# One transformer layer: transposed projections, stacks filled by DMA, score steps of four heads on 64-row tiles

**Profiler page.** How to read it: one execution, slowest core, us unless ns; L and a number is a source line. 1 busy time by engine, 2 the same in 40 slices (tenths; PEclk the granted TensorE clock), 3 DMA queues, 4 the chain that set the end, 5 groups by cost and what they waited for, 6 DMA issues and landing times.

```text
span 376.8 us, 6131 instructions
## 1 busy us (share of the span) xinstructions
PE 362.8 (96%) x2267; PEld 281.0 (75%) x2288; DVE 221.3 (59%) x462; ACT 173.1 (46%) x313; POOL 87.4 (23%) x74
## 2 busy tenths in 40 slices
PE   7998999999999999999999999999999999999993
PEld 4886866677766766667777788888888888888882
DVE  3778676777447685753558755434533543456666
ACT  5567435566345756693443443224343432223332
POOL 9715320000011001594000132244443223000000
PEclk9999999999999999999999999999999999999997
DMA  7500000000000095000000052222012200001012
GB/s 260 201 0 0 2 4 6 0 5 2 5 0 5 0 312 198 6 3 3 2 0 0 2 169 86 83 83 81 26 60 83 83 0 0 2 0 50 36 56 83
DMA packets 8921, 18.82 MB, mean 50 GB/s; under 512 B 960, under 2 KB 2240, under 8 KB 8896
## 3 DMA queue, kind: packets, MB, share of 16 engines
q1 hardware_dynamic: 7328, 15.34, 11.7%
q10 hardware_dynamic: 1568, 3.15, 2.5%
HBM read 16.12 MB, written 2.10 MB: 48 GB/s over the span
## 4 chain that ended last, share of the span: by engine, by line
PE 90%; DVE 4%; DMA 2%; ACT 1%; issue 1%; SPq 1%; DVEq 0%
PE bank L385 80%; PE bank L434 5%; PE bank L523 3%; DMA wqkv_raw<-w_qkv 1%; DMA QT<-max_rows 1%; PE bank L542 1%; PE bank L568 1%; DVE qkv_rows L903 1%; SPq L271 1%; PE bank L479 0%; DVE stats L1091 0%; DVE y L1089 0%; DVE neg_max L925 0%; DVE mag L1037 0%; DVE q_int L1086 0%
## 5 line engine op out<-in xcount | busy, mean ns | idle before, releaser
L385 PE MATMUL bank<-x1T_hi,gate_up_hi 128*128 128x512 f32 x176 | 68.7, 390 | 0.6 <-issue 0.6
L385 PE MATMUL bank<-x1T_hi,gate_up_lo 128*128 128x512 f32 x176 | 68.5, 389 | 0.0
L385 PE MATMUL bank<-x1T_lo,gate_up_hi 128*128 128x512 f32 x176 | 68.5, 389 | 0.0
L751 ACT ACTIVATE probs<-bank 128x512 f32<-128x512 f32 x96 | 50.4, 598 | 38.7 <-PE bank L385 38.6
L1048 DVE TENSOR_TENSOR val<-silu_g,bank 128x512 f32<-128x512 f32 x22 | 15.1, 687 | 60.1 <-PE bank L385 58.1
L385 PE MATMUL bank<-QT,KT 128*128 128x256 f32 (+1 forms) x128 | 44.4, 419 | 0.5 <-DMA QT<-max_rows 0.5
L933 DVE TENSOR_REDUCE neg_max<-bank 128x2 f32<-128x512 f32 x64 | 40.9, 678 | 2.3 <-PE bank L385 2.3
L364 POOL TENSOR_TENSOR gate_up_lo<-gate_up_raw,gate_up_hi 128x1024 fp32r<-128x1024 f32 x11 | 27.2, 2482 | 63.2 <-ACT gate_up_hi L762 63.2
L833 ACT ACTIVATE sign<-val 128x512 bf16<-128x512 f32 x22 | 13.9, 631 | 60.2 <-DVE val L1048 60.2
L385 PE MATMUL bank<-KT,QT 128*128 128x512 f32 (+1 forms) x128 | 39.6, 409 | 1.3 <-DVE qkv_rows L903 1.3
L385 PEld LDWEIGHTS bank<-x1T_hi,gate_up_hi 128*128 128x128 f32 x176 | 33.0, 188 | 7.6 <-issue 1.0
(11 more groups left out here) (109 smaller groups left out, 641.6 us busy)
## 6 DMA issues: line engine op xcount, KB each, us to landing
gate_up_raw<-w_gate_up SPq DMA_DIRECT2D x11, 512.0 KB, 3.5
w_down_raw<-w_down SPq DMA_DIRECT2D x11, 256.0 KB, 3.8
x<-x_tok ACTq DMA_DIRECT2D x1, 2048.0 KB, 12.5
out<-y SPq DMA_DIRECT2D x8, 256.0 KB, 2.0
wqkv_raw<-w_qkv SPq DMA_DIRECT2D x4, 384.0 KB, 5.0
xT_raw<-xT SPq DMA_DIRECT2D x1, 1024.0 KB, 4.9
wo_raw<-w_o ACTq DMA_DIRECT2D x1, 1024.0 KB, 5.2
xT_raw<-xT SPq DMA_DIRECT2D x4, 128.0 KB, 5.1
```

The costliest lines, as they stand in the source:

```text
L385: return nc.tensor.matmul(out, lhsT, rhs, start=start, stop=stop, skip_group_check=shared)
L751: nc.scalar.activation(dst, src, ACT.Exp, scale=SCALE).then_inc(exp_done, 1)
```

**Starting point.**

| | before |
|---|---|
| time, median of 3 | 379.08 us (379.03 to 380.14) |
| profiled execution | span 376.8 us |
| PE busy | 362.8 us (96%) |
| DVE busy | 221.3 us (59%) |
| ACT busy | 173.1 us (46%) |
| POOL busy | 87.4 us (23%) |
| chain that ended last | PE 90%, DVE 4%, DMA 2% |
| granted TensorE clock | 1.00 in every stretch up to 300 us, 0.97 in the last |

**Task.**

```python
q = (x @ Wq + bq).reshape(b, t, 32, 16).transpose(0, 2, 1, 3)
k = (x @ Wk + bk).reshape(b, t, 8, 16).transpose(0, 2, 1, 3)   # v likewise; k and v repeated 4 times
scores = einsum('bhqd,bhkd->bhqk', q, k) / 4 + triu(-inf, k=1)
out = einsum('bhqk,bhkd->bhqd', softmax(scores), v).reshape(b, t, 512) @ Wo + bo
x = layernorm(x + out)
inter = silu(x / 128 @ w_gate.T) * (x / 128 @ w_up.T)          # 1376 wide
inter_q = trunc(clip(inter * 128, -128, 127))
x = layernorm(x + trunc(clip(inter_q @ w_down.T * 128, -128, 127)))
```

**Change tried.**

- The projections are transposed: weights stationary, 512 tokens moving, so the bank holds 128 rows (head and dimension) by 512 tokens. ACT adds the bias and writes the high part, DVE the low part; both go to DRAM, and DMAs read them back into rows of QT and KT with a stride of four partitions. The transposes of the stacks are gone; the values are transposed (four 128x128 for each half).
- KT and QT hold two groups of key heads, rows 0 to 63 and rows 64 to 127. A score matmul takes 64 rows, and matmuls of the upper and the lower rows alternate. A step still has four query heads, two of each of two key heads; there are still 32 steps.
- The mask on the scores with keys on the partitions is gone; POOL sets the masked probabilities to zero after the exponential (`select`, 128x1024). The other mask stays on TensorE.
- The output is not transposed and not divided by step. Once for each batch the sums are gathered by DMA, inverted, sent through DRAM and spread over the partitions by DMA, and the output is multiplied on DVE; it is then already the stationary operand of the output projection.
- Projections of the second half and output projections of the first three batches are spread between the steps, six matmuls at a time (`filler`); the last batch's come behind the loop.

```diff
-            def transpose_stacks(tt): ...
-                        last = nc.tensor.transpose(bank[ring(tt)[j % 3]][:, k * P:(k + 1) * P], src, identity[:, :])
...
+            def qkv(hf, m, c, o):
+                cols = slice(m * P, (m + 1) * P)
+                mm(o, wh[:, c, cols], xh[hf][:, c, :], c == 0, False)
+                mm(o, wh[:, c, cols], xl[hf][:, c, :], False, False)
+                last = mm(o, wl[:, c, cols], xh[hf][:, c, :], False, c == C - 1)
...
-                    mm(bank[3 + a][:, :], KT[:, a, g, bh * T:bh * T + P], q, True, False, True)
-                    mm(bank[3 + a][:, :].rearrange("p (h c q) -> p h c q", h=2, c=2)[:, :, 0, :], identity_bf[:, :],
-                       early_queries[:, 0:2, :], False, True, True).then_inc(st_done, 1)
...
+            def score(s, h, i, late):
+                b, gp, rp = at(s)
+                b0, low, up = score_banks(s)
+                rows = slice(64 * h, 64 * h + 64)
+                q = QT[rows, 4 * gp + 2 * rp + i, b % 2 * T + late * P:b % 2 * T + (late + 1) * P]
+                k = KT[rows, gp, b * T:b * T + (late + 1) * P]
...
+            def weight(s, h, late):
+                b, gp, rp = at(s)
+                rows = slice(64 * h, 64 * h + 64)
+                idx = 4 * gp + 2 * rp
+                k = KT[rows, gp, b * T + late * P:b * T + (late + 1) * P]
+                q = QT[rows, idx:idx + 2, b % 2 * T + late * P:b % 2 * T + T]
...
+            def scores_and_weights(s, e):
+                pe.wait_ge(max0, s)
+                mask0(s)
+                pe.wait_ge(max_in, 64 * (e // UNIT + 1))
+                score(s, 1, 0, 0)
+                weight(e, 0, 0).then_inc(st_low, 1)
+                score(s, 1, 1, 0).then_inc(up_early, 1)
+                weight(e, 1, 1).then_inc(up_late, 1)
+                pe.wait_ge(up_early, s + 1)
+                score(s, 0, 0, 0)
+                weight(e, 1, 0).then_inc(st_up, 1)
+                score(s, 0, 1, 0).then_inc(s0_done, 1)
+                pe.wait_ge(up_late, e + 1)
+                weight(e, 0, 1).then_inc(st_late, 1)
...
+            def scores_late(s):
+                for h in range(2):
+                    pe.wait_ge((max_low, max_up)[h], s)
+                    mask1(s, h)
+                for i in range(2):
+                    low = score(s, 0, i, 1)
+                    up = score(s, 1, i, 1)
...
+            def select(e):
+                p = probs[:, e % 3, 0:2].rearrange("p b j q -> p (b j) q")
+                pool.wait_ge(exp_done, 3 * (e + 1))
+                nc.gpsimd.affine_select(out=p, in_=p, compare_op=ALU.is_ge, fill=0.0, base=0,
+                                        pattern=[[0, 2 * REP], [1, P]], channel_multiplier=-1).then_inc(masked, 1)
...
+            def stage(hf, m):
+                sp.dma_start(qk_dram[hf, m, 0], st_hi[:, m, :].bitcast(F32)).then_inc(staged[m], 16)
+                sp.dma_start(qk_dram[hf, m, 1], st_lo[:, m, :].bitcast(F32)).then_inc(staged[m], 16)
+            def stack_queries(hf, gp, cols, src, done):
+                for row, part in enumerate((0, 0, 1)):
+                    sp.dma_start(QT[row:P:4, 4 * gp:4 * gp + 4, cols].bitcast(F32),
+                                 staged_rows(hf, 1 + gp, part)[:, :, src]).then_inc(done, 16)
+            def gather_o(b):
+                sp.wait_ge(o_out, KV * (b + 1))
+                sp.dma_start(sums[:, :], o_cols[1:P:32, b % 2, :, :, :]).then_inc(sums_in, 16)
+                for rp in range(2):
+                    sp.dma_start(o_raw[64 * rp:64 * rp + 64, :, :], o_cols[0:P:2, b % 2, rp, :, :]).then_inc(o_in, 16)
+            def keep_inverse(b):
+                sp.dma_start(rs_dram[b].rearrange("j (e x) -> (j e) x", x=64), inv_sums[:, :]).then_inc(inv_out, 16)
+            def spread_inverse(b):
+                for rp in range(2):
+                    sp.dma_start(rec[64 * rp:64 * rp + 64, :, :].rearrange("p g n -> p (g n)"),
+                                 rs_dram[b][:, rp * GP * T:(rp + 1) * GP * T].unsqueeze(1).to_broadcast([REP, HD, GP * T])
+                                 ).then_inc(inv_in, 16)
...
+            def normalise_o(b):
+                nc.vector.tensor_tensor(o_n[:, :, :], o_raw[:, :, :], rec[:, :, :], ALU.mult).then_inc(o_norm, 1)
```

More of the change, by code:

```diff
@@ L44, in layer @@
     HD = 16
-    H = D // HD
-    KV = (w_qkv.shape[1] - D) // 2 // HD
-    REP = H // KV
+    KV = 8
+    REP = 4
     NB = N // T
@@ L56, in layer @@
     UH = UNIT * REP
[L57 to L61, removed]
+    MT = 6
+    V_TILE = MT - 1
+    HD2 = 2 * HD
+    MAX_ROWS = (3, 35)
+    LAG2, LAGV, LAGW = 7, 9, 22
+    LOOP = STEPS + LAGV
     SCALE = float(HD) ** -0.5
-    assert REP == 4 and C == 4 and T == 2 * P and QKV == 768
     ctx = ExitStack()
@@ L89, in layer @@
         zeros = keep("zeros", [P, BANK], BF16)
-        def in_turn(stack):
-            return lambda name, shape, dt: stack.enter_context(nc.sbuf_tensor(name, shape, dt))
+        sums = keep("sums", [P, 64], F32)
+        inv_sums = keep("inv_sums", [P, 64], F32)
         with ExitStack() as first:
             sb = in_turn(first)
[L96 to L122, removed]
@@ L141, in layer @@
-            q_int = sb("q_int", [P, 2, BANK], BF16)
-            guh = sb("gate_up_hi", [P, 2, 2, C, P], F32R)
-            gul = sb("gate_up_lo", [P, 2, 2, C, P], F32R)
+        QT = keep("QT", [P, 4 * GP, HALF], F32R)
+        KT = keep("KT", [P, GP, N], F32R)
+        probs = keep("probs", [P, 3, 3, REP, P], F32)
+        v_ones = keep("v_ones", [P, TT, KV, 2 * HD], F32)
+        max_rows = keep("max_rows", [UH, 2, 2, T], F32R)
+        with ExitStack() as first:
+            sb = in_turn(first)
+            xh = [sb(f"xT{k}_hi", [P, C, HALF], F32R) for k in range(1)]
+            xl = [sb(f"xT{k}_lo", [P, C, HALF], F32R) for k in range(1)]
+            xh.append(sb("xT1_hi", [P, C, HALF], F32R))
+            xl.append(sb("xT1_lo", [P, C, HALF], F32R))
+            vT = sb("vT", [P, HALF], F32)
+            w_raw = sb("wqkv_raw", [P, C, MT * P], F32)
+            x_raw = sb("xT_raw", [P, 2, C, HALF], F32)
@@ new lines, in layer @@
+        with ExitStack() as second:
+            sb = in_turn(second)
+            o_cols = sb("o_cols", [P, 2, 2, GP, T], F32)
+            wo_raw = sb("wo_raw", [P, C, D], F32)
+            woh = sb("wo_hi", [P, C, D], F32R)
+            wol = sb("wo_lo", [P, C, D], F32R)
+            o_raw = sb("o_raw", [P, GP, T], F32)
+            rec = sb("rec", [P, GP, T], F32)
+            o_n = sb("o_n", [P, GP, T], F32)
+            oh = sb("oT_hi", [P, GP, T], F32R)
+            ol = sb("oT_lo", [P, GP, T], F32R)
@@ L181, in layer, with by_dimension, raw_parts, tile_parts @@
         dve_step = sem("dve_step")
[L184 to L210, removed]
-        def at(s):
[L213 to L224, removed]
+        def by_dimension(cols, heads):
+            if heads:
+                return cols.rearrange("p (e r d) -> p e d r", r=REP, d=HD)
+            return cols.rearrange("p (g h d) -> p h d g", h=2, d=HD)
+        def raw_parts(w):
+            return by_dimension(w[:, D:D + P], False), by_dimension(w[:, 0:D], True), w[:, D + P:MT * P]
+        def tile_parts(w):
+            return (w[:, 0:P].rearrange("p (h d g) -> p h d g", h=2, d=HD),
+                    w[:, P:P + D].rearrange("p (e d r) -> p e d r", d=HD, r=REP), w[:, P + D:MT * P])
+        H1_DONE = {2: 1, 3: 3, 4: 5, 5: 7}
+        def h1_bank(m):
+            return 6 + m % 2 if m < 2 else 7 - m % 2
+        def at(s):
+            return s // KV, s % KV // 2, s % 2
+        def score_banks(s):
+            return (3, 4, 5) if s < LAG2 and s % 2 else (0, 1, 2)
+        def early(s):
+            return s < LAG2
+        def boundary(s):
+            return s % UNIT == 0 and 0 < s <= STEPS
+        def x1t_bank(tt):
+            return 3 + tt % 4
+        def project_bank(tt):
+            return 2 if tt == TT - 1 else 7
         def down_part(n):
@@ L235, in layer @@
         PAIRED = (I_TILES - 1) // 2
[L237 to L246, removed]
         block = ctx.enter_context(nc.Block())
@@ L355, in _ @@
-            pool.wait_ge(x1_in, 16)
-            pool.wait_ge(bias_in, 32)
-            for tt in range(TT):
-                nc.gpsimd.tensor_tensor(x1[:, tt, :], x1[:, tt, :], bo_rows[:, :], ALU.add).then_inc(x_bo, 1)
+            nc.gpsimd.affine_select(out=later_keys[:, :, :], in_=later_keys[:, :, :], compare_op=ALU.is_ge, fill=MASKED,
+                                    base=0, pattern=[[0, REP], [-1, P]], channel_multiplier=1).then_inc(consts, 1)
+            nc.gpsimd.memset(eps_col[:, :], LN_EPS).then_inc(consts, 1)
@@ new lines, in half1_ready, with transpose_bias @@
+            def half1_ready():
+                pe.wait_ge(x_hi, 2 * C)
+                pe.wait_ge(x_lo, 2 * C)
+            def transpose_bias():
+                pe.wait_ge(bias_in, 16)
+                pe.wait_ge(b_ordered, 2)
+                pe.wait_ge(consts, 1)
```

(132 more changed lines are left out.)

860 lines of the change are left out of this document (395 added, 465 removed).

**After the run.** Run time went up by 13.2%.

The changed kernel takes 428.78 us (428.28 to 431.1, four runs) against 379.16 us before: the ratio is 1.132, with a 95% interval of 1.129 to 1.135. It is 50 us slower.

A forecast was written before the change was run, and what follows sets the result against it. The prediction took TensorE to bound the kernel before, in the attention as elsewhere. From 379 us it took 71 us of savings and gave back 25 for unfilled steps, start and last batch: 333 us, range 316 to 353.

The forecast's parts named there:

- the gain from pairs of matmuls: Scores and masks of each step: pairs on upper and lower 64 rows run together, 39 us less over 32 steps.
- 10 us, for the last batch only: Last batch's sums go out, are inverted, stored, spread and multiplied with little for TensorE to do: 10 us added.
- 5 us for the way of the projected queries and keys to DRAM and back: At the start, the first stacks wait for a way to DRAM and back: an estimated 5 us added.
- Setting the masked probabilities to zero on POOL: In each step, POOL's selection should fit beside the 2.2 us of ACT.
- its 169 us: The feed-forward part, from about 207.8 us on, stays at 169 us.
- its rival: Attention steps: waits in a row idle TensorE, its clock halves, about 430 us; chance of slower 0.08.

**Why the prediction was wrong.**

Forecast were 333 us, 316 to 353, 46 us less than before; measured were 428.8, 50 us more. Of the 96 us between them, by an estimate from the marks of the traces, 32 are the gain from pairs of matmuls that did not come, 21 the division's path in the middle of the steps, which the forecast put at nothing, 11 more than forecast behind the last values, and 4 at the start. The other 28 lie between first scores and last values, in holes and half clock that stay without the path.

**The main cause: the division goes by DMAs in a row, and DVE waits for them in front of the maxima.** The sums of a batch are gathered, inverted, stored in DRAM, spread over the partitions and multiplied. The prediction gave this path 10 us, for the last batch only. It said nothing of the first three, where the wait stands in the middle of the steps. With the path left out (output undivided) the kernel took 396.2 us: it costs 32.5 of the 49.6 us, as idle time of TensorE (78 us with it, 45 without). In the changed kernel DVE stands 36.3 us in four waits for the spread of the inverses; at the first, DVE's next maxima come 10 us late, TensorE idles 8.9 us and then works at 1.2 GHz for 12 us more. Between 84 and 252 us the windows of 3 us with a granted clock of 0.6 or less hold 29 us of TensorE's work, which at full clock would be about half as long: an estimated 14 us of the time is the clock's. This part stays without the path, where 26 us of work ran in such windows; other gaps let the clock fall too. What should have been read from the diff: an engine's queue is in order, and a multiplication two steps behind the issue of a chain of DMAs will hold up whatever is behind it. Written as eight DMAs of 16 partitions in place of two with an outermost dimension of 4, the spread lands in 2.3 us and not 8.5, and the kernel took 407.3 and 409.0 us. So 21 of the 32.5 us go with the shape of one transfer. Moving the division four steps later for two batches gained nothing (428.9 us): the hole moved to the copy of the maxima, queued behind the spread, which took 11.8 us.

**"If pairs run together, that is 2,560 columns, 1.2 us instead of 2.43".** The forecast was that score matmuls on the upper and the lower 64 rows run at the same time, which saves 39 us. The condition held and the conclusion failed. In a loop of nothing else the lower half took 0.49 ns a column with the upper half running beside it, against 0.475 alone. But scores and masks of a step take 2.21 us. The kernel changes between 128-row masks, 64-row scores and 32-column values five times a step; two changes cost 0.29 us in a loop of a mask and a pair. Four of the five lie in the 2.21 us, an estimated 0.58 us of the 1.0 us that are missing. The other 0.4 us lies in the eight early score matmuls, which take 1.14 us where 0.49 would do: in the wait between upper and lower scores that share a bank (0.19 us in the trace), and in matmuls of 128 columns, 0.124 us each on one half and not 0.06. How these share it was not separated. So the term of 39 us was worth 0.22 us a step, 7 us. With the division's path left out, the stretch from first scores to last values takes 165.2 us, as long as before (165.8): TensorE was busy 17 us less there and idle 17 us more. Its waits there include 6.4 us for the maxima at every fourth step and 10.6 us in front of the output projections, and 21 us of its work ran in windows at half clock, an estimated 10 us.

**The start.** The prediction gave 5 us for the way of the projected queries and keys to DRAM and back. The first scores come 9.4 us later, mostly for another reason: DVE's two reordering copies of the bias, 128x128, last 7.8 us, until POOL's memset of QT ends. On ACT they took 0.42 us, and the first scores came 8.3 us earlier. The way through DRAM was then off the path: from 10.98 to 42.3 us the chain that ended last was TensorE's alone, with the second half's projections.

**The tail.** From the last product with the values to the first gate and up matmul it was 12.4 us before and 33.2 after; the 10 us forecast for this were 20.8. Without the inverses' path it is 22.6, so half of the 20.8 is not the path's. In that trace the last batch's output waits until 212.8 us on DVE, behind 8.7 us of other batches' work (layer norm, split, a residual), before its own split on ACT and POOL and its projection can start.

**What held.** Setting the masked probabilities to zero on POOL took 1.09 us a step, and TensorE's weight loads waited for it 2.2 us in all. The feed-forward part kept its 169 us.

**The other side.** The prediction named as its rival waits in a row in each step and a clock at half speed, 430 us. The number is close by luck and the mechanism only half: the clock was at 1.00 in the steady steps and fell in the holes, and once, at 84 to 90 us, after gaps of about 1 us and less at the change of a group of four steps, and the waits that mattered were for DMAs, not between engines in each step. A chance of 0.08 was too small for a change that puts chains of DMAs into an in-order queue of an engine on the path.

**What to carry to other kernels.**

Before a reduction or a division is moved from its step to a batch, write out its chain (gather, invert, store, spread, multiply, split), give each DMA the 1.5 to 4 us that this trace shows (8.4 to 12.5 for the spread with its outermost dimension of 4), and place the consumer that many steps later on every engine whose queue also feeds TensorE; then look at what else is queued behind the same DMAs. Row tiles of 64 pay in long runs of nothing else; count the changes between 128 and 64 rows in a step, at 0.15 us each here, before counting columns. Look at the granted clock behind each hole: behind one of 8.9 us TensorE worked at 1.2 GHz for 12 us more.

**What the runs showed of the hardware that was not expected.**

- TensorE starts a matmul on the free half of its rows ahead of the program's order: at 418.04 us an upper one started before two lower ones that stand ahead of it (418.26, 418.50). The Trainium skill, page "TensorE: Matmul & The Clock Gate", section "The mechanism", states that matmuls start strictly in program order; the starts measured here differ, and the measurement decides.
- A change between 128-row and 64-row matmuls costs 0.145 us on average, measured as 0.29 for one in and one out. The Trainium skill, page "TensorEngine Tiling (Array Packing)", section "Key Properties", states that changing the tiling mode drains TensorE; this agrees.
- One half alone, with 128 fp32r columns, starts a matmul every 0.124 us; with two halves in turn the eight of 128 were through in at most 0.64 us (419.87 to 420.51), 0.08 each.
- Two broadcast DMAs with an outermost dimension of 4 took 8.5 us for 0.52 MB with nothing beside them, at a DMA share of 0.20, and 12.5 us with refills and weights beside them. A copy of 8 KB queued behind them took 11.8 us; with the spread in eight DMAs of 16 partitions it took 3.7.
- A copy of 128x128 on DVE lasted 7.8 us, until POOL's memset had ended; DVE's subtractions of two inputs ran beside the memset before it at their usual 0.4 to 0.7 us.
